# A graph layer with seven relations: another order of the nodes on the partitions, and the small steps of the normalization on GpSimd

### What is the reference?

```python
# x: 16x512x128, adj: 16x512x512, W: 7x(128+16)x128, W_edges: 7x16, b: 512x128
shifted = jnp.roll(eye, 1, axis=0)
A_fwd = [adj, adj, shifted]
A = jnp.stack(A_fwd + [jnp.swapaxes(a, 1, 2) for a in A_fwd] + [eye])
HW = einsum('bnf,rfo->rbno', x, W[:, :F]) + einsum('rd,rdo->ro', W_edges, W[:, F:])[:, None, None, :]
out = jnp.max(jnp.einsum('rbnm,rbmo->rbno', A, HW), axis=0) + b
x = x + out
result = (x - mean(x)) / jnp.sqrt(var(x) + 1e-5)      # over the features
```

### What does the change do?

Node h*8 + k*2 + e now stands on partition h*2 + e of chunk k, with h from 0 to 63 and e 0 or 1. The loads of the adjacency, of x and of the bias, and the stores, are one transfer per chunk over all 128 partitions, where they were one per 32 partitions over all chunks; the blocks for the transposes are loaded as before. The transposes read pairs of columns, the rounded x transposed and its rest are written in that order by ScalarE and VectorE, and TensorE writes its transposes of x to PSUM in one piece per chunk. In the normalization, adding the constant, the negative mean, the power and the shift are four steps on GpSimd; before, VectorE added the constant and made the shift from the mean, and GpSimd did the power.

```diff
-    x_d = x.rearrange("g (q k c) f -> g q c k f", q=4, c=Q)
-    adj_d = adj.rearrange("g (q k c) m -> g q c k m", q=4, c=Q)
-    out_d = out.rearrange("g (q k c) f -> g q c k f", q=4, c=Q)
+    x_d = x.rearrange("g (h k e) f -> g k h e f", k=C, e=2)
+    adj_d = adj.rearrange("g (h k e) m -> g k h e m", k=C, e=2)
+    out_d = out.rearrange("g (h k e) f -> g k h e f", k=C, e=2)
...
+        def in_chunks(tile):
+            return tile[:].rearrange("p (h k e) -> p k h e", k=C, e=2)
+        def chunks_of(tile):
+            return tile[:].rearrange("p (k h e) -> p k h e", k=C, e=2)
...
+            def by_chunk(dst, src, s):
+                for k in range(C):
+                    sp.dma_start(dst[:, k, :], src[k]).then_inc(s, 16)
...
-                four(a[odd], adj_d[graph], a_in[odd])
+                by_chunk(a[odd], adj_d[graph], a_in[odd])
...
-                four(blocks[odd], blocks_d[graph], blocks_in[odd])
+                by_quadrant(blocks[odd], blocks_d[graph], blocks_in[odd])
...
-                four(xs[odd], x_d[graph], x_in[odd])
+                by_chunk(xs[odd], x_d[graph], x_in[odd])
...
-                for q in range(4):
-                    sp.dma_start(out_d[graph][q], o[odd][q * Q:(q + 1) * Q]).then_inc(stored[odd], 16)
+                for k in range(C):
+                    sp.dma_start(out_d[graph][k], o[odd][:, k, :]).then_inc(stored[odd], 16)
...
-                act.activation(xt_hi[odd][:], xt_ps[:], ACT.Copy).then_inc(xt_hi_done, 1)
+                act.activation(in_chunks(xt_hi[odd]), chunks_of(xt_ps), ACT.Copy).then_inc(xt_hi_done, 1)
...
-                dve.transpose(at[odd][:, k, :], blocks[odd][:, :, k * Q:(k + 1) * Q]).then_inc(at_tr, 1)
+                dve.transpose(at[odd][:, k, :], blocks[odd][:].rearrange("p i (h k e) -> p k i h e", k=C, e=2)[:, k]
+                              ).then_inc(at_tr, 1)
...
-                dve.tensor_tensor(xt_lo[odd][:], xt_ps[:], xt_hi[odd][:].bitcast(F32),
+                dve.tensor_tensor(in_chunks(xt_lo[odd]), chunks_of(xt_ps), in_chunks(xt_hi[odd]).bitcast(F32),
...
-            def add_eps(half, odd):
...
-                dve.tensor_scalar(var_eps[:], mean_var[:, :, 1], EPS, None, ALU.add).then_inc(var_done, 1)
-
-            def negative_shift(half, odd):
...
-                dve.scalar_tensor_tensor(out=shift[:], in0=mean_var[:, :, 0], scalar=-1.0, in1=rstd[:],
-                                         op0=ALU.mult, op1=ALU.mult).then_inc(shift_done, 1)
...
             def inverse_deviation(half, odd):
                 g = 2 * half + odd
+                pool.wait_ge(mean_done, C * (g + 1))
+                after(pool, rstd_done, g)
+                pool.tensor_tensor(var_eps[:], mean_var[:, :, 1], eps[:], ALU.add).then_inc(var_done, 1)
+                after(pool, shift_done, g)
+                pool.tensor_tensor(neg_mean[:], zeros[:, 0:C], mean_var[:, :, 0], ALU.subtract
+                                   ).then_inc(neg_mean_done, 1)
+                after(pool, o_done, C * g)
                 pool.wait_ge(var_done, g + 1)
-                after(pool, o_done, C * g)
                 pool.tensor_tensor(rstd[:], var_eps[:], neg_half[:], ALU.pow).then_inc(rstd_done, 1)
+                pool.wait_ge(neg_mean_done, g + 1)
+                pool.wait_ge(rstd_done, g + 1)
+                pool.tensor_tensor(shift[:], neg_mean[:], rstd[:], ALU.mult).then_inc(shift_done, 1)
...
-                    op = pe.transpose(xt_ps[:].rearrange("p (q k c) -> p k q c", q=4, k=C)[:, k], xs[odd][:, k, :],
-                                      ident)
+                    op = pe.transpose(xt_ps[:, k * P:(k + 1) * P], xs[odd][:, k, :], ident)
```

More of the change, by code:

```diff
@@ L48, in graph_layer @@
     assert FEAT == P and OUT == P and NODES == 512 and GRAPHS % 2 == 0
-    x_d = x.rearrange("g (q k c) f -> g q c k f", q=4, c=Q)
-    adj_d = adj.rearrange("g (q k c) m -> g q c k m", q=4, c=Q)
-    out_d = out.rearrange("g (q k c) f -> g q c k f", q=4, c=Q)
-    bias_d = b.rearrange("(q k c) o -> q c k o", q=4, c=Q)
+    x_d = x.rearrange("g (h k e) f -> g k h e f", k=C, e=2)
+    adj_d = adj.rearrange("g (h k e) m -> g k h e m", k=C, e=2)
+    out_d = out.rearrange("g (h k e) f -> g k h e f", k=C, e=2)
+    bias_d = b.rearrange("(h k e) o -> k h e o", k=C, e=2)
     blocks_d = adj.rearrange("g (i r) (q m) -> g q r i m", r=Q, q=4)
@@ L86, in graph_layer @@
         zeros = sb("zeros", [P, 2 * C])
+        eps = sb("eps", [P, C])
         blocks = [sb(f"blocks{n}", [P, NODES // Q, P]) for n in range(2)]
@@ L118, in graph_layer @@
         rstd = sb("rstd", [P, C])
+        neg_mean = sb("neg_mean", [P, C])
         shift = sb("shift", [P, C])
@@ L171, in graph_layer @@
         var_done = sem("var_done")
+        neg_mean_done = sem("neg_mean_done")
         rstd_done = sem("rstd_done")
@@ L198, in _, with by_quadrant @@
         def _(sp):
-            def four(dst, src, s):
+            def by_quadrant(dst, src, s):
                 for q in range(4):
                     sp.dma_start(dst[q * Q:(q + 1) * Q], src[q]).then_inc(s, 16)
+            def by_chunk(dst, src, s):
+                for k in range(C):
+                    sp.dma_start(dst[:, k, :], src[k]).then_inc(s, 16)
             def load(odd, graph, after_first=False):
@@ L216, in load @@
                 after(sp, y_mm, graph - 1)
-                four(xs[odd], x_d[graph], x_in[odd])
+                by_chunk(xs[odd], x_d[graph], x_in[odd])
             def store(odd, graph):
                 after(sp, o_done, C * (graph + 1))
-                for q in range(4):
-                    sp.dma_start(out_d[graph][q], o[odd][q * Q:(q + 1) * Q]).then_inc(stored[odd], 16)
-            four(xs[0], x_d[0], x_in[0])
-            four(a[0], adj_d[0], a_in[0])
-            four(blocks[0], blocks_d[0], blocks_in[0])
+                for k in range(C):
+                    sp.dma_start(out_d[graph][k], o[odd][:, k, :]).then_inc(stored[odd], 16)
+            by_chunk(xs[0], x_d[0], x_in[0])
+            by_chunk(a[0], adj_d[0], a_in[0])
+            by_quadrant(blocks[0], blocks_d[0], blocks_in[0])
             sp.dma_start(w[:], W[:, 0:FEAT, :].rearrange("r f o -> f r o")).then_inc(w_in, 16)
             load(1, 1)
-            four(bias, bias_d, bias_in)
+            by_chunk(bias, bias_d, bias_in)
             load(0, 2, after_first=True)
@@ L243, in _ @@
                     sp.wait_ge(done, before + n + 1)
-                    sp.dma_start(out_d[GRAPHS - 1][:, :, j], o[1][:, j, :]).then_inc(stored[1], 16)
+                    sp.dma_start(out_d[GRAPHS - 1][j], o[1][:, j, :]).then_inc(stored[1], 16)
             for s in stored:
@@ L308, in spread_sums @@
                 for k in range(C):
-                    act.activation(sum_rows[:].rearrange("p (q k c) -> p k q c", q=4, k=C)[:, k],
-                                   misc_ps[:, 0:P].rearrange("p (q c) -> p q c", q=4), ACT.Copy,
+                    act.activation(in_chunks(sum_rows)[:, k], misc_ps[:, 0:P].rearrange("p (h e) -> p h e", e=2), ACT.Copy,
                                    scale=chunk_mask[:, k:k + 1]).then_inc(sum_rows_done, 1)
@@ L392, in _ @@
             dve.memset(zeros[:], 0.0).then_inc(pads_zero, 1)
+            dve.memset(eps[:], EPS).then_inc(pads_zero, 1)
             dve.wait_ge(tables_in, 16)
@@ L427, in take_max @@
                     after(dve, back_tr, g)
-                    nodes = "p (q k c) -> p q k c"
-                    op = dve.tensor_tensor(best_by_chunk[:].rearrange("p (k q c) -> p q k c", k=C, q=4),
-                                           ps.rearrange(nodes, q=4, k=C), best[:].rearrange(nodes, q=4, k=C),
+                    nodes = "p (h k e) -> p h k e"
+                    op = dve.tensor_tensor(best_by_chunk[:].rearrange("p (k h e) -> p h k e", k=C, e=2),
+                                           ps.rearrange(nodes, k=C, e=2), best[:].rearrange(nodes, k=C, e=2),
                                            ALU.max)
@@ L446, in statistics @@
                 after(dve, mean_done, C * g)
+                after(dve, neg_mean_done, g)
+                after(dve, var_done, g)
                 for j in range(C):
@@ L456, in mean_and_variance @@
                     dve.bn_aggr(mean_var[:, j, :], stats[:, j, :]).then_inc(mean_done, 1)
-            def add_eps(half, odd):
-                g = 2 * half + odd
-                dve.wait_ge(mean_done, C * (g + 1))
-                after(dve, rstd_done, g)
-                dve.tensor_scalar(var_eps[:], mean_var[:, :, 1], EPS, None, ALU.add).then_inc(var_done, 1)
-            def negative_shift(half, odd):
-                g = 2 * half + odd
-                dve.wait_ge(rstd_done, g + 1)
-                dve.scalar_tensor_tensor(out=shift[:], in0=mean_var[:, :, 0], scalar=-1.0, in1=rstd[:],
-                                         op0=ALU.mult, op1=ALU.mult).then_inc(shift_done, 1)
             def split_z(g):
@@ L511, in step @@
                 mean_and_variance()
-                add_eps(*prev)
```

(7 more changed lines are left out.)

### Where does the old version spend its time?

How to read it: one execution, slowest core, us unless ns; L and a number is a source line. 1 busy time by engine, 2 the same in 40 slices (tenths; PEclk the granted TensorE clock), 3 DMA queues, 4 the chain that set the end, 5 groups by cost and what they waited for, 6 DMA issues and landing times.

```text
span 246.8 us, 4859 instructions
## 1 busy us (share of the span) xinstructions
PE 214.6 (87%) x934; PEld 160.8 (65%) x934; DVE 207.2 (84%) x428; ACT 165.8 (67%) x463; POOL 181.0 (73%) x192
## 2 busy tenths in 40 slices
PE   0398099799999999999999999999999999999930
PEld 0154068468686878787787778787878687877820
DVE  0226268899999999999999999999999999999761
ACT  2227262978869696859694969687885969593601
POOL 3001388797969899969898898989996989796110
PEclk9999869999999999999999999999999999999995
DMA  6999999998999998999999998999899999701011
GB/s 136 191 214 200 195 206 193 201 166 190 186 223 187 213 207 180 195 223 198 169 216 201 222 192 197 201 217 206 184 186 229 189 202 195 130 0 43 3 44 42
DMA packets 63015, 43.01 MB, mean 174 GB/s; under 512 B 4192, under 2 KB 54752, under 8 KB 63008
## 3 DMA queue, kind: packets, MB, share of 16 engines
q1 hardware_dynamic: 62880, 42.68, 93.5%
q0 software_dynamic: 128, 0.26, 0.5%
HBM read 38.73 MB, written 4.19 MB: 174 GB/s over the span
## 4 chain that ended last, share of the span: by engine, by line
PE 38%; SPq 20%; DMA 12%; issue 11%; DVE 8%; ACT 7%; POOLq 0%; DVEq 0%; ACTq 0%
SPq L202 17%; DMA xs<-in_x_dram 8%; PE rel_ps L657 6%; DMA blocks<-in_adj_dram 5%; PE rel_ps L658 4%; PE rel_ps L659 4%; PE y_ps L657 3%; DVE best L422 3%; PE y_ps L659 3%; PE y_ps L658 3%; PE z_ps L658 3%; PE z_ps L659 3%; PE z_ps L657 3%; PE rel_ps L741 2%; ACT a_hi L257 2%
## 5 line engine op out<-in xcount | busy, mean ns | idle before, releaser
L550 POOL TENSOR_TENSOR a_lo<-a,a_hi 128x512 fp32r<-128x512 f32 x60 | 76.3, 1293 | 1.6 <-ACT a_hi L257 1.6
L375 DVE STREAM_TRANSPOSE at<-blocks 128x512 f32<-128x512 f32 x64 | 44.0, 692 | 14.3 <-DMA blocks<-in_adj_dram 14.3
L267 ACT ACTIVATE at_hi<-at 128x512 fp32r<-128x512 f32 x64 | 40.9, 640 | 2.9 <-DVE at L375 2.9
L257 ACT ACTIVATE a_hi<-a 128x512 fp32r<-128x512 f32 x64 | 39.5, 617 | 4.8 <-DMA a<-in_adj_dram 4.8
L557 POOL TENSOR_TENSOR at_lo<-at,at_hi 128x512 fp32r<-128x512 f32 x30 | 38.2, 1295 | 1.4 <-ACT at_hi L267 1.4
L564 POOL TENSOR_TENSOR x_lo<-xs,x_hi 128x512 fp32r<-128x512 f32 x15 | 21.2, 1415 | 21.3 <-ACT x_hi L277 21.3
L277 ACT ACTIVATE x_hi<-xs 128x512 fp32r<-128x512 f32 x15 | 9.5, 632 | 39.8 <-DMA xs<-in_x_dram 39.8
L425 DVE TENSOR_TENSOR best<-rel_ps,best 128x512 f32<-128x512 f32 x48 | 32.9, 685 | 2.8 <-PE rel_ps L741 1.6
L285 ACT ACTIVATE o<-t,shift,rstd 128x128 f32<-128x128 f32 x62 | 25.7, 483 | 12.9 <-DVE shift L468 12.6
L594 POOL TENSOR_TENSOR rstd<-var_eps,neg_half 128x4 f32<-128x4 f32 x16 | 16.3, 1021 | 14.1 <-DVE var_eps L462 14.1
L657 PE MATMUL y_ps<-at_hi,x_hi 128*128 128x512 f32 x60 | 26.3, 438 | 0.0
(11 more groups left out here) (74 smaller groups left out, 510.2 us busy)
## 6 DMA issues: line engine op xcount, KB each, us to landing
a<-in_adj_dram SPq DMA_DIRECT2D x64, 256.0 KB, 4.8
blocks<-in_adj_dram SPq DMA_DIRECT2D x64, 256.0 KB, 8.3
xs<-in_x_dram SPq DMA_DIRECT2D x64, 64.0 KB, 6.1
out_dram<-o SPq DMA_DIRECT2D x64, 64.0 KB, 2.7
w<-in_w_dram SPq DMA_DIRECT2D x1, 448.0 KB, 10.8
bias<-in_b_dram SPq DMA_DIRECT2D x4, 64.0 KB, 5.8
tables<-in_tables_dram POOLq DMA_DIRECT2D x1, 194.5 KB, 4.0
w_edge<-in_w_dram POOLq DMA_DIRECT2D x1, 56.0 KB, 5.4
```

The lines of the kernel that those rows point to most:

```text
L257: act.activation(a_hi[odd][:, j, :], a[odd][:, j, :], ACT.Copy, accum_out=sums[odd][:, j:j + 1]).then_inc(a_hi_done, 1)
L267: act.activation(at_hi[odd][:, k, :], at[odd][:, k, :], ACT.Copy, accum_out=sums[odd][:, C + k:C + k + 1]).then_inc(at_hi_done, 1)
L375: dve.transpose(at[odd][:, k, :], blocks[odd][:, :, k * Q:(k + 1) * Q]).then_inc(at_tr, 1)
L550: pool.tensor_tensor(a_lo[odd][:, j, :], a[odd][:, j, :], a_hi[odd][:, j, :].bitcast(F32), ALU.subtract).then_inc(a_lo_done, 1)
```

### What were the times without the change?

| | before |
|---|---|
| measured time, median of 3 | 248.16 us |
| profiled execution, span | 246.8 us |
| TensorE busy | 214.6 us (87%) |
| VectorE busy | 207.2 us (84%) |
| GpSimd busy | 181.0 us (73%) |
| ScalarE busy | 165.8 us (67%) |
| moved by DMA | 43.01 MB, mean 174 GB/s |

### What happened to the run time?

Slower: a run takes 2.0% more time than it did.

| | before | after |
|---|---|---|
| measured time, median | 248.0 us (247.1 to 248.35, 4 runs) | 253.43 us (251.0 to 254.4, 4 runs) |
| ratio, 95% interval | 1 | 1.0203 (1.0146 to 1.0259) |
| profiled execution, span | 246.8 us | 252.5 us |
| VectorE busy | 207.2 us | 190.4 us |
| GpSimd busy | 181.0 us | 198.7 us |

A forecast was written before the change was run, and what follows sets the result against it. The prediction took TensorE and a nearly full VectorE to hold the steady state, with GpSimd capping the gain. Its terms summed as 248.2 - 9 - 1 + 0.3 = 238.5 us, with a range of 232 to 247 us.

The forecast's parts named there:

- That the two small steps on VectorE mostly wait for GpSimd, and that TensorE waits for maxima behind them: Normalization: adding the constant (1.19 us) and the shift (0.69 us) mostly wait for GpSimd; TensorE waits about 0.8 us a graph.
- That GpSimd gets 0.6 us a graph more, and the gain is 0.6 us a graph: Steady state: three added small steps bring GpSimd from 11.9 to 12.5 us a graph, capping the gain at about 0.6.
- minus 9 us in the sum: Steady state: the gain of about 0.6 us a graph, taken over 15 graphs.
- That transfers over all partitions only help: Start and loads: transfers over all partitions may shorten the start and bring x earlier, counted as 1 us without a measured price.
- The end, plus 0.3 us: Kernel's end: the last graph's small steps stand one behind the other on GpSimd, some 0.3 us longer.
- The strided transposes at equal cost: Transposes: their strided reads were expected to cost the same as before.
- The other side, 254 us by a wait for x and a full GpSimd: Loop's pace: x no earlier, GpSimd keeps its 1.1 us wait, pace 13.5 us, about 254 us; slower: 0.15.
- Its three terms, 11.9, 1.1 and 0.6 us: GpSimd's pace on the slower side, per graph: its work 11.9, its wait for x 1.1, the added steps 0.6 us.

### Why was the prediction wrong?

Forecast were 238.5 us, in a range of 232 to 247 us; measured were 253.43 us, 2% slower than before. Main cause: SyncE's issuing of the transfers became the pace. A transfer of one chunk over all 128 partitions took 0.54 to 0.61 us to issue, where a transfer of four chunks over 32 partitions took 0.32 to 0.33 us. There are twelve of them in a graph, and the issues of a graph went from 9.7 to 12.6 us; in both, some 2 us of it is the first load of x, held behind the loads ahead of it. SyncE had some 3.4 us between its groups of issues before, and could give 2.0 of them; the remaining 0.85 us made the pace 13.96 us a graph for 13.11. With the new layout and transfers alone, and the normalization as it was, the kernel took 257.85 us beside 248.17 us. With only the order of the issues changed in the whole change, the stores behind the next load of the adjacency, it took 245.83 us: the issues were as dear, but x was no longer held, and they summed to 10.6 us a graph.

Point by point:

- **That the two small steps on VectorE mostly wait for GpSimd, and that TensorE waits for maxima behind them: right.** With the steps gone VectorE was busy 190.4 us for 207.2, and TensorE's wait of 9.0 us for VectorE's maxima left the list of waits, as it did with the steps moved alone. The Trainium skill, "SBUF — State Buffer", section "Who interferes with whom", has VectorE and GpSimd share a pair of ports as an exclusive lock; the trace agrees, with 0.70 us on average for an addition on VectorE that took 0.17 us when GpSimd was idle.
- **That GpSimd gets 0.6 us a graph more, and the gain is 0.6 us a graph: mis-sized.** The steps themselves took 0.66 us more (1.65 us for 0.99). But VectorE, now earlier, did its subtractions for the transposed adjacency at the same time as GpSimd's three small steps on the row sums, and these took 1.37 us for 0.61. In that graph GpSimd's 11.6 us of work became 13.0, and 13.1 was the pace of before. VectorE's subtractions grew as well, from 0.81 to 1.17 us on average, two in a graph, which gave back half of the 1.4 us that it was rid of. With the normalization's steps moved alone the kernel took 247.82 us beside 248.17 us (ratio 0.9971, 0.994 to 1.0001), GpSimd busy 49.2 of 50 us and never waiting. This term, minus 9 us in the sum, was close to zero.
- **That transfers over all partitions only help: the step that failed.** They stood in the sum at minus 1 us, for the start, and nothing stood there for issuing them, though the timeline of before had SyncE's issues at 9.7 of 13.1 us a graph. By the data they are quicker: a quarter of the adjacency landed 3.7 us after its issue for 4.8. The Trainium skill's page "SBUF — State Buffer", section "Door 1: The DMA port swizzle", says that 32 partitions reach 8 of the 16 ports that transfers use and 128 all; the shorter landing and the share of the DMA engines, 80.3% for 93.5% with the same bytes, agree with it. The start did gain: the first store was issued at 50.0 us for 53.7, and at 52.0 us with the layout and transfers alone. But the issuing cost 9.4 us in the eleven graphs from the first store to the twelfth, and 10.3 us with the layout and transfers alone. With nothing of the 9 us gained by the normalization's steps alone, the layout and its transfers took the kernel from 247.82 to 253.43 us, 5.6 us more where 1 us less was counted; the two misses together are the 15 us between forecast and measurement.
- **The end, plus 0.3 us: right.** From the last mean to the first normalized row passed 1.81 us for 1.52. **The strided transposes at equal cost: right,** 0.70 us for 0.69.
- **The other side, 254 us by a wait for x and a full GpSimd:** the time was near by luck, the reason half right. x did come late, but because SyncE issued late; GpSimd alone holds the kernel at about 248 us, not at 254. Its three terms, 11.9, 1.1 and 0.6 us, also add up to 13.6 us a graph and not to 13.5, and the eleven waits in 148 us that were read as a pace of about 13 us would make 13.5; the stores show 13.1.

Doubling the number of issues for x and the stores in the kernel before, with the same bytes, took it to 269.36 us: its SyncE had no more than some 2 us a graph to give. Left open is which property of the new transfers, 128 partitions or the pattern of row pairs in DRAM, makes their issue longer: no run parts the two. The other order of the issues was not tried in the kernel before, so what it is worth there is not shown. Also open is why the normalization's move saves 4.4 us on top of the new layout (253.43 for 257.85 us), when it saves nothing alone; of the 3.4 us between the two profiled executions 2.0 lie ahead of the first store, 0.9 in the eleven graphs behind it and 0.5 at the end.

### What carries over to other kernels?

Price the issuing queue like an engine: add up its issues in one round of the loop, and ask how much it waits before it holds the others. Here a transfer that landed sooner cost more to issue, and the short ones, stores of 64 KB, then left the DMA engines with little work (a busy share of 0.24 to 0.32 behind them); another order of the issues made up for it. When small work moves from VectorE to GpSimd, look for the steps of the two that will now run side by side: here that took back a good part of the gain, and the longer work on GpSimd the rest.

### What was not expected of the hardware?

- The time to issue a transfer depended on its form and not on its bytes: 0.32 us for 32 partitions with four rows of 512 bytes, 0.33 us with four rows of 2 KB, 0.32 us for 16 partitions with four rows of 512 bytes, 0.54 to 0.61 us for 128 partitions with one row, of 512 bytes or of 2 KB (medians).
- GpSimd's additions on 128x8 numbers took 0.65 and 0.53 us beside VectorE's subtractions, and 0.20 us otherwise: the wait goes in both directions.
- SyncE spent up to 2.7 us in one issue of x, behind the blocks, in the kernel before, and up to 2.9 us in the whole change; with the stores issued between the adjacency and the blocks the longest took 0.63 us. What holds it there, no row shows.
